# First attention: own logits and maxima of two head groups taken together, three score banks as one tile

## Chip, cores and metric

The kernel runs as one launch on the 8 cores of a Trainium2 chip. Four batches are shared out so that two cores work on one batch; they don't exchange data. The metric is the device time of the slowest core in microseconds (us). TensorE multiplies matrices, VectorE (DVE), ScalarE (ACT) and GpSimd (POOL) work elementwise, SyncE (SP) issues transfers. Each has its own queue and they meet at semaphores. TensorE writes its results to PSUM, which this stage uses as eight banks of 512 float32 columns on 128 partitions.

## What is computed

Two transformer layers in float32, each an attention and a feed-forward part with block-wise 4-bit rounding, under a modulated layer norm. The change touches the first attention of 32 heads of size 8 over 512 tokens, whose logits are corrected by a triangular solve:

```python
Mw = jnp.where(strict, jnp.einsum('bhtd,bhsd->bhts', wh, wh) * bh[..., None], 0.0)
rhs = jnp.where(strict, jnp.einsum('bhtd,bhjd->bhtj', wh, kh) * bh[..., None], 0.0)
Bmat = jax.scipy.linalg.solve_triangular(Mw + jnp.eye(t, dtype=Mw.dtype), rhs, lower=True)
qk = jnp.einsum('bhid,bhjd->bhij', qh, kh)
qw = jnp.where(incl, jnp.einsum('bhid,bhtd->bhit', qh, wh), 0.0)
logits = (qk - jnp.einsum('bhit,bhtj->bhij', qw, Bmat)) * SCALE
logits = jnp.where(incl, logits, -1e+30)
p = jax.nn.softmax(logits, axis=-1)
o = jnp.einsum('bhij,bhjd->bhid', p, vh)
```

## The kernel before

The program runs stage after stage: `start` (loads, projections), `sweep` (within chunks of 8 tokens), `path_attention`, the output projection, a feed-forward, the second attention, a second feed-forward. The change is in `path_attention`, but for the shape of `lg`, which `sweep` writes (L514).

`path_attention` works on 64 chunks of 8 tokens (`NCH`, `C`) and two head groups of 16 heads (`NG`), so on 128 pieces n = 2i + r of group r and chunk i; 16 heads x 8 tokens fill the 128 partitions. Piece n of chunk i has 8(i + 1) logits: 8i against earlier tokens, which TensorE computes as scores from the moved keys z, and 8 own ones, which `sweep` left in `lg`. The work of a pair of pieces is laid out by hand on each queue:

- **TensorE**, L751 to L764: `scores` of both pieces, then `turn` of the two pieces before them, then a block of `values` if one is due. `scores(n)` waits until z is copied (L699), multiplies z on for the next chunk into one of two banks `ps_z` (L703), waits for the exponential of piece n - 3, as the scores have three banks, `ps_s[n % 3]` (L708), and writes the scores (L711). z and scores of a piece use different quarters of the array and can run side by side. `turn` transposes the exponentials by up to four matmuls (L721). `values` of four chunks of one group (L738) comes three pieces behind the last of the four (L628), so for group 0 in the pair behind each fourth chunk and for group 1 one pair later.
- **VectorE**, L849 to L866: for each piece of the pair `largest`: a copy of the own logits behind the scores in the bank (L813), then the negated maximum of the bank (L815); then two copies of turned exponentials (L656); from the second half on two steps that round the feed-forward weights (L859); after every eighth chunk an extraction of two instructions (L821, L825).
- **ScalarE**, L777 to L788: two copies of z (L775), then for each piece the exponential with its sum (L787), which waits for the piece's maximum (L783).
- **GpSimd**: block diagonals for z and scores (L661), well ahead.

## Time and profile before

| | |
|---|---|
| runs, us | 475.06, 466.47, 476.29 (median 475.06) |
| profiled execution, us | 469.21 |
| its span (slowest core, core 5) | 467.2 |
| spans of the eight cores | 459.4 to 467.2 |
| mean granted TensorE clock | 0.879 (core 5) to 0.905 |
| busy on core 5 | TensorE 78%, VectorE 77%, ScalarE 40%, GpSimd 28% |
| the first attention's pairs | from 116.3 to 304 us |

### The profile page before, as it was taken

What the parts mean: (1) busy time and instruction counts of PE and PEld (TensorE: products, weight loads), DVE (VectorE), ACT (ScalarE), POOL (GpSimd) and SP (SyncE); (2) the same over time, 40 slices, a digit from 0 to 9 for tenths busy, and PEclk for the clock granted to TensorE, in tenths of its full rate; (3) what the DMA queues carried; (4) which work ended last, traced back from release to release, by engine and by line L of the source; (5) the groups of instructions that cost most, each with busy time, mean ns of one, the idle gap of its engine ahead of it and who ended that gap; (6) DMA issues with size and microseconds to landing.
All of it is one profiled execution on the core that took longest, in us unless ns stands there. A gap on an engine that the chain in (4) does not pass through costs nothing. (4 is left out here: it accounts for less than half of the span.)

```text
span 467.2 us, 7801 instructions; the slowest of 8 cores (459.4 to 467.2 us)
## 1 busy us (share of the span) xinstructions
PE 364.3 (78%) x2774; PEld 200.9 (43%) x2774; DVE 357.5 (77%) x793; ACT 187.3 (40%) x538; POOL 128.8 (28%) x156
## 2 busy tenths in 40 slices
PE   1757777656988889588889789865787998999785
PEld 0223344324555555344444444443463544555533
DVE  3779799998767789888899899777875555665475
ACT  1283000031756666353565555511310356566120
POOL 6970366652734323230322081001001000000000
PEclk9995599998557999887899999996878999999959
DMA  6910000000000000000000000000000000000000
GB/s 165 285 67 1 1 1 0 0 0 1 3 1 2 2 1 3 1 1 1 1 2 1 1 1 2 1 1 0 0 0 3 0 0 1 0 1 2 1 1 11
DMA packets 3753, 6.67 MB, mean 14 GB/s; under 512 B 1611, under 2 KB 2635, under 8 KB 3499
## 3 DMA queue, kind: packets, MB, share of 16 engines
q1 hardware_dynamic: 3603, 5.92, 4.4%
q0 software_dynamic: 112, 0.26, 0.3%
q8 instruction: 22, 0.36, 0.3%
q14 instruction: 16, 0.13, 0.1%
HBM read 6.05 MB, written 0.13 MB: 13 GB/s over the span
## 5 line engine op out<-in xcount | busy, mean ns | idle before, releaser
L711 PE MATMUL path_s<-keep_z,path_bdq 64*64 64x8 f32 (+62 forms) x504 | 80.9, 435 | 7.7 <-ACT keep_prob L787 7.5
L703 PE MATMUL path_z<-keep_z,path_bdh 64*64 64x8 f32 (+61 forms) x496 | 74.9, 429 | 3.8 <-DVE path_bdq L661 3.8
L787 ACT ACTIVATE keep_prob<-path_s,path_nmax 128x8 f32<-128x8 f32 (+42 forms) x128 | 61.1, 478 | 34.1 <-DVE path_nmax L815 32.5
L775 ACT COPY keep_z<-path_z 128x8 f32<-128x8 f32 (+61 forms) x124 | 43.5, 370 | 45.9 <-PE path_z L703 44.3
L661 POOL TENSOR_TENSOR path_bdh<-keep_seen,keep_same 128x256 f32<-128x256 f32 x31 | 27.4, 883 | 115.5 <-PE path_s L711 105.7
L815 DVE TENSOR_REDUCE path_nmax<-path_s 128x1 f32<-128x8 f32 (+42 forms) x128 | 54.9, 429 | 4.4
L656 DVE COPY keep_probT<-path_t 128x128 f32<-128x128 f32 (+3 forms) x128 | 56.5, 482 | 0.6 <-PE path_t L721 0.2
L721 PE MATMUL path_t<-keep_ident,keep_prob 128*128 128x128 f32 x320 | 54.5, 304 | 0.7 <-DVE keep_probT L656 0.7
L721 PEld LDWEIGHTS path_t<-keep_ident,keep_prob 128*128 128x128 f32 x320 | 36.3, 150 | 27.8 <-issue 14.5
L553 PE MATMUL sweep_v<-keep_probT,keep_same 128*128 128x512 f32 (+7 forms) x64 | 30.5, 606 | 19.2 <-DVE keep_probT L486 19.2
L738 PE MATMUL path_o<-keep_probT,keep_v 128*32 128x128 f32 (+3 forms) x640 | 29.4, 308 | 19.9 <-DVE keep_probT L656 19.9
L703 PEld LDWEIGHTS path_z<-keep_z,path_bdh 64*64 64x64 f32 x496 | 31.9, 158 | 30.0 <-issue 20.7
L813 DVE COPY path_s<-keep_lg 128x8 f32<-128x8 f32 x128 | 20.8, 162 | 24.1 <-PE path_s L711 23.3
L711 PEld LDWEIGHTS path_s<-keep_z,path_bdq 64*64 64x64 f32 x504 | 30.8, 157 | 16.8 <-ACT keep_prob L787 15.8
L738 PEld LDWEIGHTS path_o<-keep_probT,keep_v 128*32 128x32 f32 (+3 forms) x640 | 16.9, 118 | 30.0 <-DVE keep_probT L656 23.9
L1218 ACT ACTIVATE att_prob<-att_s,att_nmax 128x512 f32<-128x512 f32 x32 | 21.7, 683 | 19.8 <-DVE att_nmax L1268 19.8
L536 POOL TENSOR_TENSOR sweep_kprod<-keep_moved,keep_w 128x64 f32<-128x64 f32 (+6 forms) x14 | 18.9, 1347 | 34.1 <-SPq L479 17.1
L661 POOL TENSOR_TENSOR path_bdq<-keep_seen,keep_same 128x256 f32<-128x256 f32 x31 | 27.7, 895 | 0.0
L1268 DVE TENSOR_REDUCE att_nmax<-att_s 128x2 f32<-128x1024 f32 x16 | 19.5, 1221 | 8.8 <-PE att_s L1133 8.8
L523 ACT COPY keep_z<-keep_moved 128x512 f32<-128x512 f32 x4 | 4.1, 1135 | 52.7 <-DVE keep_moved L508 52.7
L787 ACT ACTIVATION_READ_ACCUMULATOR keep_prob<-path_s,path_nmax 128x1 f32 x128 | 24.9, 195 | 0.0
L553 PEld LDWEIGHTS sweep_v<-keep_probT,keep_same 128*128 128x128 f32 x64 | 11.7, 220 | 27.9 <-DVE keep_probT L486 20.2
(217 smaller groups left out, 631.3 us busy)
## 6 DMA issues: line engine op xcount, KB each, us to landing
keep_wqkvT<-in_wqkvT SPq DMA_DIRECT2D x1, 1536.0 KB
keep_wg<-in_wg SPq DMA_DIRECT2D x1, 704.0 KB
start_qkvb<-in_qkvb SPq DMA_DIRECT2D x1, 512.0 KB, 8.0
keep_b_v<-in_b_v SPq DMA_DIRECT2D x1, 512.0 KB
keep_woT<-in_woT SPq DMA_DIRECT2D x1, 512.0 KB
start_wmod<-in_wmod SPq DMA_DIRECT2D x2, 192.0 KB, 7.3
start_wmod<-in_wmod SPq DMA_DIRECT2D x1, 384.0 KB, 7.6
keep_wd<-in_wd SPq DMA_DIRECT2D x1, 352.0 KB
```

What stands on the lines that cost most here:

```text
L553: ins = nc.tensor.matmul(ps_v[g][:, lo:c0 + BANK, :].rearrange("p c n -> p (c n)"), keep["same"][:], prod[g][:, lo:c0 + BANK, :].rearrange ...
L656: nc.vector.tensor_copy(probT[r][kb % 2][:, 0:j, i % BCH, :], ps_t[n % 2][:, 0:j * P].rearrange("p (j f) -> p j f", f=P))\
L661: return eng.tensor_tensor(dst[:].rearrange("p c (h d) -> p c h d", d=HD), src[:, :, k * BCH:(k + 1) * BCH].rearrange("p d c -> p c d").un ...
L703: ins = nc.tensor.matmul(ps_z[n % 2][rows, 0:C * i], bdh[r][i // BCH % 2][rows, i % BCH, :], now[rows, :], start=True, stop=True)
L711: ins = nc.tensor.matmul(ps_s[n % 3][rows, 0:C * i], bdq[r][i // BCH % 2][heads, i % BCH, :], now[heads, :], start=True, stop=True)
L721: ins = nc.tensor.transpose(ps_t[n % 2][:, j * P:(j + 1) * P], prob[r][i % BCH][:, j * P:(j + 1) * P], keep["ident"][:])
L738: ins = nc.tensor.matmul(ps_o[q0:q0 + QH * HD, (r * OCH + at) * QH * C:(r * OCH + at + BCH) * QH * C] .rearrange("p (c f) -> p c f", c=BCH ...
L775: nc.scalar.copy(z[r][(i + 1) % 2][:, 0:C * i], ps_z[n % 2][:, 0:C * i]).then_inc(z_copied, 1)
L787: nc.scalar.activation(prob[r][i % BCH][:, 0:size(i)], ps_s[n % 3][:, 0:size(i)], ACT.Exp, bias=nmax[:, col:col + 1], accum_out=rsum[:, co ...
L813: nc.vector.tensor_copy(ps_s[n % 3][:, C * i:size(i)], lg[r][:, C * i:size(i)]).then_inc(own_in, 1)
L815: nc.vector.tensor_reduce(nmax[:, col:col + 1], ps_s[n % 3][:, 0:size(i)], AX_X, ALU.max, negate=True).then_inc(max_done, 1)
L1218: nc.scalar.activation(prob[n % 2][k][:], ps_s[n % 2][:, k, :], ACT.Exp, bias=nmax[:, n, k:k + 1], accum_out=rsum[:, n, k:k + 1]).then_inc ...
```

## The change

- The three score banks become one tile of three banks, the two logits tiles one tile.
- `largest` is called once for a chunk. It waits for the scores of both groups. Where the two banks of the chunk lie next to each other (i mod 3 = 0 or 2) it copies both groups' own logits by one instruction and takes both maxima by one. Otherwise (i mod 3 = 1: banks 2 and 0) it makes two copies and then two maxima, with one wait between.
- `max_done` counts chunks, so both exponentials of a chunk wait for both maxima.
- In chunks with i mod 3 = 1 group 1 goes first. Waits that relied on n - 2 being the same group's piece are written by position: TensorE's for z, a new one of ScalarE's z copy for scores, and those of the extraction.

The diff, with unchanged lines left out:

```diff
@@ sweep @@
-                    nc.vector.scalar_tensor_tensor(keep["lg"][g][:].rearrange("p (c i) -> p i c", i=C), last(keep["after"][:], NCH),
+                    nc.vector.scalar_tensor_tensor(keep["lg"][:, g, :].rearrange("p (c i) -> p i c", i=C), last(keep["after"][:], NCH),
@@ path_attention @@
-        ps_s = [m.ps(f"s{r}", [P, 512]) for r in range(3)]
+        ps_s = m.ps("s", [P, 3, 512])
...
-        order = [(r, i) for i in range(NCH) for r in range(NG)]
+        order = [(r, i) for i in range(NCH) for r in (range(NG - 1, -1, -1) if i % 3 == 1 else range(NG))]
...
-        extract_at = {pos[NG - 1, ob * OCH + OCH - 1] + LT + 2: ob for ob in range(NCH // OCH)}
+        extract_at = {NG * (ob * OCH + OCH) - 1 + LT + 2: ob for ob in range(NCH // OCH)}
@@ path_attention, TensorE, scores(n) @@
-                    if n and z_before(n - 1):
-
-                        pe.wait_ge(z_copied, z_before(n - 1))
+                    if i > 1:
+
+                        pe.wait_ge(z_copied, z_before(max(pos[r, i - 1], n - 2) + 1))
...
-                            ins = nc.tensor.matmul(ps_s[n % 3][rows, 0:C * i], bdq[r][i // BCH % 2][heads, i % BCH, :], now[heads, :],
+                            ins = nc.tensor.matmul(ps_s[rows, n % 3, 0:C * i], bdq[r][i // BCH % 2][heads, i % BCH, :], now[heads, :],
@@ path_attention, ScalarE @@
                         if i == 1:
                             act.wait_ge(keep["z_begun"], 2 * (r + 1))
-
+                        else:
+                            act.wait_ge(s_done, scores_through(pos[r, i - 1]))
                         nc.scalar.copy(z[r][(i + 1) % 2][:, 0:C * i], ps_z[n % 2][:, 0:C * i]).then_inc(z_copied, 1)
...
-                    act.wait_ge(max_done, n + 1)
+                    act.wait_ge(max_done, n // NG + 1)
...
-                    nc.scalar.activation(prob[r][i % BCH][:, 0:size(i)], ps_s[n % 3][:, 0:size(i)], ACT.Exp,
+                    nc.scalar.activation(prob[r][i % BCH][:, 0:size(i)], ps_s[:, n % 3, 0:size(i)], ACT.Exp,
@@ path_attention, VectorE @@
-                def largest(n):
-
-                    r, i = order[n]
-                    col = r * NCH + i
+                def largest(i):
+
                     if i:
-                        vec.wait_ge(s_done, scores_through(n))
-                    elif n >= 3:
-                        vec.wait_ge(exp_done, n - 2)
-                    nc.vector.tensor_copy(ps_s[n % 3][:, C * i:size(i)], lg[r][:, C * i:size(i)]).then_inc(own_in, 1)
-                    vec.wait_ge(own_in, n + 1)
-                    nc.vector.tensor_reduce(nmax[:, col:col + 1], ps_s[n % 3][:, 0:size(i)], AX_X, ALU.max,
-                                            negate=True).then_inc(max_done, 1)
+                        vec.wait_ge(s_done, scores_through(NG * i + NG - 1))
+                    first = min(pos[r, i] % 3 for r in range(NG))
+                    adjacent = abs(pos[0, i] % 3 - pos[1, i] % 3) == 1
+                    for r in range(1 if adjacent else NG):
+                        g = slice(r, NG if adjacent else r + 1)
+                        b = slice(first, first + NG) if adjacent else slice(pos[r, i] % 3, pos[r, i] % 3 + 1)
+                        copied = nc.vector.tensor_copy(ps_s[:, b, C * i:size(i)], lg[:, g, C * i:size(i)])
+                    copied.then_inc(own_in, 1)
+                    vec.wait_ge(own_in, i + 1)
+                    for r in range(1 if adjacent else NG):
+                        g = slice(r, NG if adjacent else r + 1)
+                        b = slice(first, first + NG) if adjacent else slice(pos[r, i] % 3, pos[r, i] % 3 + 1)
+                        found = nc.vector.tensor_reduce(nmax[:].rearrange("p (r n) -> p r n", r=NG)[:, g, i],
+                                                        ps_s[:, b, 0:size(i)], AX_X, ALU.max, negate=True)
+                    found.then_inc(max_done, 1)
...
-                    vec.wait_ge(pv_done, v_blocks.index((NG - 1, (ob + 1) * OCH // BCH - 1)) + 1)
+                    vec.wait_ge(pv_done, 1 + max(v_blocks.index((r, (ob + 1) * OCH // BCH - 1)) for r in range(NG)))
...
-                    for n in both:
-                        if n < S:
-                            largest(n)
+                    if pair < S:
+                        largest(pair // NG)
@@ program @@
-            keep["lg"] = [m.sb(f"lg{r}", [P, T]) for r in range(NG)]
+            keep["lg"] = m.sb("lg", [P, NG, T])
```

## Rows read from the trace of the kernel before

**Rows 1.** The page's first line: the profiled execution

```profile
span 467.2 us, 7801 instructions; the slowest of 8 cores (459.4 to 467.2 us)
```

**Rows 2.** Busy time by stage, stretch and its length first, then engine busy (instructions), granted clock

```profile
116.00:210.00 94.00, 79.53 (x1024) 47.04 (x1024) 74.70 (x263) 57.31 (x240) 37.37 (x44) 0.80 0.01 2
210.00:304.00 94.00, 80.69 (x866) 41.44 (x864) 83.02 (x187) 51.44 (x138) 22.67 (x26) 0.95 0.01 1
```

**Rows 3.** The page's costliest groups: busy, mean ns | idle before, releaser

```profile
L787 ACT ACTIVATE keep_prob<-path_s,path_nmax 128x8 f32<-128x8 f32 (+42 forms) x128 | 61.1, 478 | 34.1 <-DVE path_nmax L815 32.5
...
L813 DVE COPY path_s<-keep_lg 128x8 f32<-128x8 f32 x128 | 20.8, 162 | 24.1 <-PE path_s L711 23.3
```

**Rows 4.** Timeline of VectorE in pair 31: start, duration, engine, line, operation [idle before]

```profile
177.48 0.16 DVE L813 COPY path_s<-keep_lg 128x8 f32<-128x8 f32 x1
177.68 0.42 DVE L815 TENSOR_REDUCE path_nmax<-path_s 128x1 f32<-128x256 f32 x1
178.02 0.16 DVE L813 COPY path_s<-keep_lg 128x8 f32<-128x8 f32 x1
...
178.55 0.74 DVE L656 COPY keep_probT<-path_t 128x256 f32<-128x256 f32 x2
179.21 0.16 DVE L813 COPY path_s<-keep_lg 128x8 f32<-128x8 f32 x1
```

**Rows 5.** Single lines: count, duration ns min/median/max, first and last start, forms

```profile
L1268 DVE TENSOR_REDUCE att_nmax<-att_s x16: 1212/1224/1225, 378.9 to 428.0; 128x2 f32<-128x1024 f32 x16
...
L815 DVE TENSOR_REDUCE path_nmax<-path_s x128: 166/428/692, 116.5 to 303.4; 128x1 f32<-128x8 f32 x2, 128x1 f32<-128x16 f32 x2, 128x1 f32<-128x24 f32 x2, 128x1 f32<-128x32 f32 x2
...
L787 ACT ACTIVATE keep_prob<-path_s,path_nmax x128: 268/478/688, 116.7 to 304.2; 128x8 f32<-128x8 f32 x2, 128x16 f32<-128x16 f32 x2, 128x24 f32<-128x24 f32 x2, 128x32 f32<-128x32 f32 x2
```

**Rows 6.** Timeline of ScalarE and of TensorE in pair 31

```profile
178.13 0.47 ACT L787 ACTIVATE keep_prob<-path_s,path_nmax 128x256 f32<-128x256 f32 x1
...
179.13 0.64 ACT L775 COPY keep_z<-path_z 128x256 f32<-128x256 f32 x2
...
178.75 0.43 PE L711 MATMUL path_s<-keep_z,path_bdq 64*64 64x256 f32 x2
...
179.02 0.38 PE L711 MATMUL path_s<-keep_z,path_bdq 64*64 64x256 f32 x2
179.33 0.66 PE L721 MATMUL path_t<-keep_ident,keep_prob 128*128 128x128 f32 x4
```

**Rows 7.** Timeline of TensorE and VectorE around first values pair 36

```profile
195.76 1.66 PE L738 MATMUL path_o<-keep_probT,keep_v 128*32 128x128 f32 x24 [2.50 <-DVE keep_probT L656]
...
198.41 0.70 PE L711 MATMUL path_s<-keep_z,path_bdq 64*64 64x296 f32 x2
...
198.90 0.70 PE L711 MATMUL path_s<-keep_z,path_bdq 64*64 64x296 f32 x2
...
198.71 0.17 DVE L813 COPY path_s<-keep_lg 128x8 f32<-128x8 f32 x1 [1.43 <-PE path_s L711]
...
199.70 0.17 DVE L813 COPY path_s<-keep_lg 128x8 f32<-128x8 f32 x1 [0.31 <-PE path_s L711]
```

**Rows 8.** Timeline of TensorE: scores alone behind a wait, 448 columns

```profile
272.78 0.97 PE L711 MATMUL path_s<-keep_z,path_bdq 64*64 64x448 f32 x4 [0.23 <-ACT keep_prob L787]
```

**Rows 9.** Timeline of VectorE: where the first free pair begins

```profile
118.51 0.17 DVE L813 COPY path_s<-keep_lg 128x8 f32<-128x8 f32 x1
```

**Rows 10.** Timeline of VectorE: where pairs 35 and 36 begin

```profile
190.43 0.15 DVE L813 COPY path_s<-keep_lg 128x8 f32<-128x8 f32 x1
...
193.81 0.16 DVE L813 COPY path_s<-keep_lg 128x8 f32<-128x8 f32 x1
```

**Rows 11.** Busy time in stretches of 2 us, columns as in rows 2

```profile
142.00:144.00 2.00, 2.00 (x30) 1.14 (x22) 1.39 (x7) 1.53 (x7) 1.77 (x3) 0.50 0.00 0
...
146.00:148.00 2.00, 2.00 (x38) 1.34 (x35) 1.41 (x6) 1.37 (x6) 0.00 (x0) 0.84 0.03 8
...
194.00:196.00 2.00, 0.24 (x8) 0.27 (x12) 1.97 (x6) 1.17 (x4) 0.00 (x0) 0.60 0.00 0
```

## The prediction

> **What bounds the kernel now.** I read the core table and the page's first two parts, then the busy time by stage, then the costliest groups with what ended their idle time, and last the timeline of single pairs. The change touches one stage, the first attention: 64 pairs, one pair being chunk i of both head groups, between 116 and 304 us of a span of 467.2 us [rows 1, 2]. No engine fills this stage. In its first half VectorE is busy 74.7 of 94 us and TensorE 79.5, in its second half, where VectorE also rounds weights, 83.0 and 80.7 [rows 2]. So each pair has to be asked for itself what ends last. The page says where the give is: the exponential waited 32.5 us for a maximum, and the copy of own logits 23.3 us for scores [rows 3]; that copy is the first thing VectorE does in a pair.
>
> I number pairs from 0 and sort them by i modulo 4, since a block of values (L738) falls behind the turns of pairs 0 and 1 of each four:
> - free pairs (i mod 4 = 2 or 3): no values. Pair 31 is typical: copy 177.48, maximum 177.68, second copy 178.02, turned copies 178.55, next pair's copy 179.21, VectorE never idle, 1.73 us [rows 4].
> - first values pairs (0): values wait for a turned copy, TensorE stands idle, then VectorE waits for the first scores.
> - second values pairs (1): values run straight behind the turns; TensorE, or VectorE with the extraction, sets the length.
>
> **What the change removes.** One head now takes 0.54 us from copy to copy at 256 columns (177.48 to 178.02): the maximum starts 0.20 behind the copy and lasts 0.42, and the next instruction starts 0.08 before its end; two heads take 1.07 (to 178.55) [rows 4]. The merged copy has 16 elements in place of 8, taken at one copy's price. The merged maximum over 2x256 is one over 512 elements: 0.69 us. That two results instead of one cost nothing is seen in the second attention, where 128x2 out of 1024 takes 1.22 us, on the line that one-result reductions give (166 ns at 8 columns, 692 at 512, so 1.04 ns a column) [rows 5]. So merged: 0.20 + 0.69 - 0.08 = 0.81, saving 0.26 us of VectorE. Two banks lie side by side in pairs with i mod 3 = 0 or 2, 43 of 64. The other 21 run copy, copy, maximum, maximum with one wait for the copies in place of two. Two such copies in a row the trace doesn't show; between no overlap (0.16 apart) and an overlap of 0.08 I take the overlap, as the maximum and what follows it are the nearest rows: 0.08 + 0.20 + 2 x 0.34 = 0.96, saving 0.11 (0.03 at the other bound, 1.7 us over 21 pairs). In sum 43 x 0.26 + 21 x 0.11 = 13.5 us of VectorE.
>
> **What it ties together.** The merged copy waits for both heads' scores, and both exponentials for the merged maximum. There are three score banks: scores n need the exponential of n - 3, so the second scores of the next pair (2i+3) need the first exponential of this one (2i). Now that exponential needs only its own maximum. After the change: merged copy, merged maximum, exponential 2i, scores 2i+3, next merged copy. That is a closed chain, and no maximum of pair i+1 can start ahead of it. At 256 columns, full clock: 0.20 copy + 0.69 maximum + 0.03 (a maximum that ended at 178.10 let the exponential start at 178.13) + 0.62 (exponential start to scores start, 178.13 to 178.75) + 0.65 (both passes, 178.75 to 179.02 + 0.38) + 0.09 (estimate: scores at 198.90 + 0.70, the copy behind them at 199.70) = 2.28 us [rows 4 to 7]. It stretches with the columns: 2.08 ns each for the maximum, 0.83 for the exponential (268 ns at 8, 688 at 512) [rows 5], 1.67 for the scores (0.97 us at 448 columns [rows 8]), 4.58 together. At half clock scores take 0.49 + 0.70 = 1.19 us at 296 columns (198.41, 198.90 [rows 7]), with 3.33 ns a column.
>
> The Trainium skill, in its page "Perfetto Trace Analysis", section "Optimizing Tensor Performance", wants independent matmul groups to rotate through PSUM banks so that emptying one overlaps the next group's matmuls. The kernel before does that, and one reduction over two banks gives it up; by that rule the change loses, as the chain says.
>
> **Sum.**
> 1. Free pairs without weight steps, i = 2, 3, 6, 7 ... 30, 31, sixteen of them, the first from 118.51 [rows 9], the last from 177.48 [rows 4]: together 23.9 us now. Their chains (those to 15 at half clock) add up to 29.5: **+5.6**. VectorE's turned copies (0.7 us) don't cover the chain, so none of its saving counts here.
> 2. Free pairs of the second half, 34, 35, 38 ... 62, fifteen: weight steps fill VectorE. Pair 35 lasts 3.38 us [rows 10] without idle; its chain is 2.46, so it gains 0.26. Ten gain so, three are within 0.25 of nothing (-0.3 together), and pairs 59 and 62, without weight steps, wait for the chain (3.3 and 3.4 us against 2.7 and 2.8): -2.6 - 0.3 + 1.2 = **-1.7**.
> 3. First values pairs, fifteen: VectorE waits for second in place of first scores, two passes later: 1.67 ns a column (0.99 us at half clock: copies at 198.71 and 199.70, both waiting [rows 7]), less 0.26. That is nothing below pair 20, 0.1 at 28, 0.3 to 0.6 from 36 on: **+3.4**.
> 4. Second values pairs: nine are bound by VectorE (extraction or weight steps) and gain 0.26, the others are TensorE's own length: **-2.3**.
> 5. The 21 pairs that are not merged: 0.15 back each, **+3.1**.
> 6. The last pair's two exponentials start one maximum later: **+0.3**.
>
> Other edits are nothing. The reversed order (i mod 3 = 1) makes the first scores of two pairs in three wait for a z copy of the pair just before; in pair 31 that copy ends at 179.13 + 0.64 = 179.77, and the turns (from 179.33, 0.66 us) hide it till 179.95 or so [rows 6]. Were it bare by 0.1 us in 42 pairs, that would be 4 us; this goes to the upper end. ScalarE's added wait is for scores that TensorE has issued ahead of the z it copies. The logits tile of the sweep changes shape only.
>
> So 5.6 - 1.7 + 3.4 - 2.3 + 3.1 + 0.3 = +8.4. The clock comes on top: it stood at 0.5 until 146 us and fell to 0.5 again in three first values pairs, first after TensorE had stood 2.50 us [rows 7, 11]. Values and scores there took 195.76 to 199.70, 3.9 us, half of it the clock's, about 1.9 us a fall. Behind the change the exponential starts one head (0.57 us) later against VectorE, and the turns with it, and the pair is 0.26 shorter: the pause shrinks from 2.5 to about 1.7 us. As it shrinks by a third I take one fall of three as gone, -1.9; bounds are all three gone (-5.6) and two more (+3.8). The profiled execution took 469.2 us (467.2 of span and 2.0 around it): 469.2 + 8.4 - 1.9 = **475.7 us**. The median of the three runs shown is 475.1, 1.2% above the profiled one, the lowest 466.5; the sum is made against the profiled one.
>
> **Rivals.**
> - *VectorE's saving comes through.* If the second scores are always there when VectorE has ended its turned copies, 13.5 us go: 455.7 us. For it speaks the second half's 83 of 94 us; against it that the chain is longer than all but a few free pairs of the first half. A rule speaks for it: the Trainium skill, "VectorE: DVE Perf Modes", "Rules for kernel authors", wants few operations, whatever the semaphores. The fixed 0.26 us per merged head agrees with it.
> - *The clock rises later.* From 142 to 144 us TensorE was busy all the time at 0.5, and the rise came in 146 to 148 [rows 11]. The chain adds 0.35 us of pause to each free pair there (5.6 over sixteen), so the rise may wait for the longer turns of pair 20, four pairs later. At half clock two values pairs lose about 1.5 us each and two free pairs 0.3 each (estimates: turns, values and four passes take twice as long, as at 195.76): +3.6, and with no fall gone 469.2 + 8.4 + 3.6 = 481.2 us. It decides if the granted clock is still 0.5 after 155 us. This is the slower side.
> - *All three falls go.* 469.2 + 8.4 - 5.6 = 472.0 us.
>
> **Chances and range.** Forecast 0.49, saving through 0.07, later clock or further falls 0.29, all falls gone 0.15. A difference of 2%, 9.4 us, is about what a measurement of this kernel can tell from no change; the forecast's upper edge lies on it. Slower by over 2% (above 478.6): 0.29 and a seventh of the forecast's, 0.36; faster (below 459.8): 0.07; between: 0.57. The range runs from all falls gone with the chains 0.25 us shorter than worked out (468) to the later clock with the bare z copies (485.2, say 486); the likeliest alone spans 472 to 480.
>
> **What would show it.** The copy and the maximum come 85 times each in place of 128; a merged maximum at 256 columns takes 0.69 us. Right, if pair 31 lasts about 2.3 us from copy to copy, VectorE's idle time before the copies grows from 23 to some 45 us with scores named, and those scores in turn wait for the exponential in nearly every free pair of the first half. The second half should be within 3 us of its length. Wrong, if free pairs of the first half keep 1.7 us, or if the clock falls at other places.

## Result and profile after

The changed kernel takes 482.74 us (median of six runs, 480.49 to 488.49) against 466.81 us for the kernel before: ratio 1.030, 95% interval 1.024 to 1.036, so slower by 3.0%. The forecast was 475.7 us in a range of 468 to 486. The time lies in the range; the class that was called likeliest, within 2%, did not come.

The profiled execution took 481.19 us, with a span of 479.2 us on core 3. The page, its first lines and the costliest groups of the first attention (busy, mean ns of one, idle before and its releaser); they answer to [rows 1, 3], and line numbers have moved: L815 is the own copy, L821 the maximum, L788 the exponential.

```profile
span 479.2 us, 7837 instructions; the slowest of 8 cores (469.3 to 479.2 us)
...
PE 375.7 (78%) x2774; PEld 205.2 (43%) x2774; DVE 347.4 (72%) x707; ACT 182.5 (38%) x538; POOL 128.5 (27%) x156
...
L711 PE MATMUL path_s<-keep_z,path_bdq 64*64 64x8 f32 (+62 forms) x504 | 82.9, 432 | 12.5 <-ACT keep_prob L788 12.0
L788 ACT ACTIVATE keep_prob<-path_s,path_nmax 128x8 f32<-128x8 f32 (+42 forms) x128 | 60.1, 474 | 66.0 <-DVE path_nmax L821 65.6
...
L821 DVE TENSOR_REDUCE path_nmax<-path_s 128x2 f32<-128x16 f32 (+42 forms) x85 | 46.2, 564 | 2.2
...
L815 DVE COPY path_s<-keep_lg 128x16 f32<-128x16 f32 (+1 forms) x85 | 12.5, 169 | 41.2 <-PE path_s L711 41.0
...
L711 PEld LDWEIGHTS path_s<-keep_z,path_bdq 64*64 64x64 f32 x504 | 29.8, 151 | 24.7 <-ACT keep_prob L788 23.1
```

The two lines of scores on the page of before, with the same columns:

```profile
L711 PE MATMUL path_s<-keep_z,path_bdq 64*64 64x8 f32 (+62 forms) x504 | 80.9, 435 | 7.7 <-ACT keep_prob L787 7.5
...
L711 PEld LDWEIGHTS path_s<-keep_z,path_bdq 64*64 64x64 f32 x504 | 30.8, 157 | 16.8 <-ACT keep_prob L787 15.8
```

VectorE does less: 85 copies and 85 maxima in place of 128 each. But it now waits 41.0 us for scores ahead of a copy (23.3 before), the exponentials wait 65.6 us for a maximum (32.5), and the scores, on TensorE and its weight loads together, 12.0 + 23.1 = 35.1 us for an exponential (7.5 + 15.8 = 23.3 before). Copy waits for scores, scores for exponential, exponential for maximum: that is the ring of the prediction, on the page.

One turn of it, the timeline of pairs 30 (merged) and 31 (not merged); columns as in [rows 4]:

```profile
177.48 0.18 DVE L815 COPY path_s<-keep_lg 128x16 f32<-128x16 f32 x1 [0.65 <-PE path_s L711]
177.69 0.68 DVE L821 TENSOR_REDUCE path_nmax<-path_s 128x2 f32<-128x496 f32 x1
...
178.40 0.47 ACT L788 ACTIVATE keep_prob<-path_s,path_nmax 128x248 f32<-128x248 f32 x1 [0.67 <-DVE path_nmax L821]
...
179.01 0.64 PE L711 MATMUL path_s<-keep_z,path_bdq 64*64 64x248 f32 x4
...
179.70 0.24 DVE L815 COPY path_s<-keep_lg 128x8 f32<-128x8 f32 x2 [0.67 <-PE path_s L711]
179.97 0.76 DVE L821 TENSOR_REDUCE path_nmax<-path_s 128x1 f32<-128x256 f32 x2
180.64 0.74 DVE L656 COPY keep_probT<-path_t 128x256 f32<-128x256 f32 x2
...
182.08 0.18 DVE L815 COPY path_s<-keep_lg 128x16 f32<-128x16 f32 x1 [0.69 <-PE path_s L711]
```

Pair 30: copy to maximum 0.21, maximum 0.68, 0.03 to the exponential (178.40), 0.61 to the scores (179.01), 0.64 of passes, 0.05 to the next copy: 2.22 us. Pair 31 lasts 2.38, where it lasted 1.73 [rows 4]. VectorE stands idle 0.65 to 0.69 us in each.

The span by stage on the slowest cores, worked out from the first and last start of the lines that bound each stage, in us; the third column is the changed kernel in run e11 below:

| stage | before, core 5 | after, core 3 | e11, core 0 |
|---|---|---|---|
| up to the first own copy | 116.3 | 114.0 | 116.0 |
| 63 pairs, first own copy of pair 0 to that of pair 63 | 186.2 | 190.7 | 192.4 |
| from there to the divided heads | 10.3 | 10.2 | 10.3 |
| output projection and feed-forward | 47.1 | 46.5 | 49.3 |
| projections of the second attention | 19.0 | 20.6 | 18.0 |
| second attention, first to last maximum | 49.1 | 55.4 | 49.1 |
| its rest | 13.2 | 14.6 | 13.2 |
| second feed-forward, to the end | 26.0 | 27.1 | 26.4 |
| span | 467.2 | 479.2 | 474.8 |

So only part of the 12.0 us between the two profiles is in the stage that was changed: 4.5 in the pairs and nothing behind them (over all eight cores the pairs take 190.6 to 195.7 us, 185.6 to 187.0 before). The largest part stands in stages whose code is the same: 1.6 + 6.3 + 1.4 = 9.3 us around the second attention. The core table, and busy time with the granted clock (third number from the end) in stretches of core 3 and, the last line, of core 5:

```profile
core 2: 477.7 us, clock 0.872
core 3: 479.2 us, clock 0.865
core 4: 472.6 us, clock 0.895
core 5: 469.3 us, clock 0.898
```

```profile
142.00:144.00 2.00, 1.65 (x20) 0.83 (x18) 1.30 (x7) 1.19 (x7) 2.00 (x4) 1.00 0.01 4
...
192.00:194.00 2.00, 2.00 (x14) 1.22 (x13) 1.93 (x5) 1.01 (x5) 1.39 (x2) 0.50 0.00 0
...
200.00:202.00 2.00, 2.00 (x18) 0.74 (x16) 0.02 (x1) 0.41 (x1) 0.00 (x0) 0.50 0.00 0
212.00:214.00 2.00, 0.59 (x15) 0.38 (x16) 1.97 (x8) 0.84 (x3) 0.00 (x0) 1.00 0.02 4
...
230.00:232.00 2.00, 2.00 (x17) 0.56 (x10) 0.00 (x0) 0.50 (x2) 0.00 (x0) 0.50 0.04 8
...
386.00:400.00 14.00, 13.10 (x71) 6.97 (x71) 7.21 (x10) 7.75 (x20) 0.80 (x2) 0.81 0.00 1
...
386.00:400.00 14.00, 12.65 (x84) 6.87 (x82) 8.30 (x12) 8.08 (x21) 0.80 (x2) 1.00 0.00 1
```

Cores 2 and 3 went through the second attention at a granted clock of 0.81, the other six at 1.00, where that stage takes 49.1 us as before. Executions of the kernel before show such cores too, so a comparison of two executions has to look at this first; the six cores at 1.00 have spans of 469.3 to 473.8 us, where the kernel before has 459.4 to 467.2.

### The profile page after: what moved, and what is told of

The parts are those of the page before. It is cut to its first block and busy times, and to the rows that moved or that the text cites. A ratio compares the mean times of both kernels' runs of the same rounds, so it can differ in the third digit from the quotient of the medians.

```text
span 479.2 us, 7837 instructions; the slowest of 8 cores (469.3 to 479.2 us)
## 1 busy us (share of the span) xinstructions
PE 375.7 (78%) x2774; PEld 205.2 (43%) x2774; DVE 347.4 (72%) x707; ACT 182.5 (38%) x538; POOL 128.5 (27%) x156
## 5 line engine op out<-in xcount | busy, mean ns | idle before, releaser
L711 PE MATMUL path_s<-keep_z,path_bdq 64*64 64x8 f32 (+62 forms) x504 | 82.9, 432 | 12.5 <-ACT keep_prob L788 12.0
L788 ACT ACTIVATE keep_prob<-path_s,path_nmax 128x8 f32<-128x8 f32 (+42 forms) x128 | 60.1, 474 | 66.0 <-DVE path_nmax L821 65.6
L703 PE MATMUL path_z<-keep_z,path_bdh 64*64 64x8 f32 (+61 forms) x496 | 73.5, 421 | 3.8 <-DVE path_bdq L661 3.8
L776 ACT COPY keep_z<-path_z 128x8 f32<-128x8 f32 (+61 forms) x124 | 42.7, 373 | 23.9 <-PE path_z L703 22.8
L821 DVE TENSOR_REDUCE path_nmax<-path_s 128x2 f32<-128x16 f32 (+42 forms) x85 | 46.2, 564 | 2.2
L703 PEld LDWEIGHTS path_z<-keep_z,path_bdh 64*64 64x64 f32 x496 | 30.9, 154 | 29.5 <-issue 20.1
L815 DVE COPY path_s<-keep_lg 128x16 f32<-128x16 f32 (+1 forms) x85 | 12.5, 169 | 41.2 <-PE path_s L711 41.0
L738 PE MATMUL path_o<-keep_probT,keep_v 128*32 128x128 f32 (+3 forms) x640 | 27.4, 292 | 16.7 <-DVE keep_probT L656 16.7
L711 PEld LDWEIGHTS path_s<-keep_z,path_bdq 64*64 64x64 f32 x504 | 29.8, 151 | 24.7 <-ACT keep_prob L788 23.1
L738 PEld LDWEIGHTS path_o<-keep_probT,keep_v 128*32 128x32 f32 (+3 forms) x640 | 15.7, 111 | 26.0 <-DVE keep_probT L656 20.5
L788 ACT ACTIVATION_READ_ACCUMULATOR keep_prob<-path_s,path_nmax 128x1 f32 x128 | 25.3, 198 | 0.0
L1243 POOL COPY att_wide<-att_rinv 128x256 f32<-128x256 f32 x8 | 3.2, 400 | 81.2 <-DVE att_rinv L1278 73.9
```

Of the source, the lines that this page charges most:

```text
L703: ins = nc.tensor.matmul(ps_z[n % 2][rows, 0:C * i], bdh[r][i // BCH % 2][rows, i % BCH, :], now[rows, :], start=True, stop=True)
L711: ins = nc.tensor.matmul(ps_s[rows, n % 3, 0:C * i], bdq[r][i // BCH % 2][heads, i % BCH, :], now[heads, :], start=True, stop=True)
L738: ins = nc.tensor.matmul(ps_o[q0:q0 + QH * HD, (r * OCH + at) * QH * C:(r * OCH + at + BCH) * QH * C] .rearrange("p (c f) -> p c f", c=BCH ...
L776: nc.scalar.copy(z[r][(i + 1) % 2][:, 0:C * i], ps_z[n % 2][:, 0:C * i]).then_inc(z_copied, 1)
L788: nc.scalar.activation(prob[r][i % BCH][:, 0:size(i)], ps_s[:, n % 3, 0:size(i)], ACT.Exp, bias=nmax[:, col:col + 1], accum_out=rsum[:, co ...
L821: found = nc.vector.tensor_reduce(nmax[:].rearrange("p (r n) -> p r n", r=NG)[:, g, i], ps_s[:, b, 0:size(i)], AX_X, ALU.max, negate=True)
```

## Experiments

The theory: the loss in the stage is the ring, it comes from tying the two heads' banks, and VectorE's saving lies in its idle time. The rivals: the other edits (reversed order, moved waits) cost it; one of the two ties alone costs it; the clock does.

**e1: all edits but the merging.** Per head a copy behind its own scores and a maximum, each exponential behind its own maximum.

```diff
-                    act.wait_ge(max_done, n // NG + 1)
+                    act.wait_ge(max_done, max_needed(n))
...
+        def together(i):
+            return False
...
+        def exps_joined(i):
+            return together(i)
...
+                    wait_both = together(i)
...
+                    for n in pieces:
+                        if not copies_joined(i) and not together(i):
+                            if not wait_both and i:
+                                vec.wait_ge(s_done, scores_through(n))
+                            copy_own(i, *one(n))
+                        vec.wait_ge(own_in, own_needed(pieces[-1] if together(i) else n))
+                        find_max(i, *one(n))
```

The next ones switch these: `together` merges a chunk's instructions where the banks are neighbours, `wait_both` puts the wait for both scores ahead, `exps_joined` lets `max_needed` ask for both maxima.

> All edits of the change but one: a copy and a maximum for each head again, each with its own waits (scores of its own, exponential after its own maximum). The one tile of banks, the reversed order in a third of the chunks, the z waits by position and ScalarE's added wait stay. If the ring of merged maximum, exponential, scores and merged copy is what costs, this is the kernel before within 1%: about 467 us, ratio 0.99 to 1.01, pair 31 about 1.7 us. If the other edits cost (the reversed order, the z copy wait, ScalarE's wait), it stays near the changed kernel: 475 us or more, ratio 1.02 to 1.03.

Measured: 472.27 us, ratio 1.010 (1.007 to 1.013). The timeline of its pair 31:

```profile
176.07 0.16 DVE L834 COPY path_s<-keep_lg 128x8 f32<-128x8 f32 x1
...
177.80 0.16 DVE L834 COPY path_s<-keep_lg 128x8 f32<-128x8 f32 x1
```

1.73 us, and the sixteen free pairs of the first half take 23.9, both as before. There the reversed order and its z copies are hidden, as costed. The 1% is elsewhere: on the profiled core the second half's values pairs are 2.7 us longer (36.8 + 38.7 against 35.5 + 37.3), and all eight cores have the longer form of the later stages (19.0 us of projections, 26.0 of second feed-forward) that only two had before. The clock goes with it: from pair 36 on it fell to 0.50 in four pairs on seven of the cores, where before it was three on seven of the cores. Core 7 of e1, on which it fell in two, has pairs of 182.9 us, shorter than any core of the kernel before. Cores 3 and 4 stood at 0.50 for 17.1 us behind 150 us by the clock's records, as five cores of before did, and have 186.1 us, against 185.6 to 186.2 there. So at the same clock the other edits cost the pairs next to nothing; whether they bring the further falls stays open.

**e2: both ties, nothing merged.** As e1, but with both waits of the change.

```diff
-            return together(i)
+            return True
...
-                    wait_both = together(i)
+                    wait_both = True
```

> The waits of the change without its merging: four instructions as before (copy, maximum, copy, maximum), but the first copy waits for both heads' scores and both exponentials wait for both maxima, in every pair. Ring theory: the ring is longer than the changed kernel's by the 0.26 us that merging saves, pair 31 about 2.5 us, the sixteen free pairs of the first half 3 to 4 us more than in the changed kernel, VectorE's 13 us come back in the second half, so ratio 1.04 to 1.06. Rival, that the instruction over two banks is slow itself or hurts TensorE or ScalarE: without it the time falls back to the kernel before, ratio 1.00 to 1.01, pair 31 below 1.9 us.

Measured: 493.39 us (488.85 to 499.25), pair 31:

```profile
188.38 0.17 DVE L834 COPY path_s<-keep_lg 128x8 f32<-128x8 f32 x1 [0.67 <-PE path_s L738]
...
190.89 0.17 DVE L834 COPY path_s<-keep_lg 128x8 f32<-128x8 f32 x1 [0.69 <-PE path_s L738]
```

2.51 us, and 33.1 over the sixteen. The ties are the cost; merging gives part of it back (29.2).

**e9 and e10: one tie each.** e9 has only e2's second edit, the wait for both scores ahead of the first copy; e10 only its first, both maxima ahead of both exponentials.

> All edits but the merging, four instructions in the old order (copy, maximum, copy, maximum), each exponential behind its own maximum; only the wait for the scores of both groups is put ahead of the first copy. Ring theory: the chain copy 0.20, maximum 0.42, 0.03, 0.62, 0.65, 0.09 = 2.01 us in pair 31 (1.73 separate, 2.38 merged, 2.51 with both waits), the sixteen free pairs of the first half about 27 us (23.9 separate, 33.1 with both waits), the execution 471 to 473 us beside 467. Rival, that the wait for the second scores is what costs and the exponentials' wait nothing: pair 31 at 2.5 us and 33 us over the sixteen.

> The other wait alone: four instructions in the old order, each copy behind its own scores, but both exponentials behind both maxima. Ring theory: the ring now runs through the second copy and its maximum, 0.20 + 0.42 and the same rest: 2.01 us in pair 31, about 27 us over the sixteen free pairs, 471 to 473 us. Rival, that the exponentials' wait is what costs: pair 31 at 2.5 us, 33 us over the sixteen, and the kernel with the wait for scores alone at 1.73.

Measured: 487.49 us (two runs) and 484.61 us (three), where 471 to 473 was expected of both. In the profiled executions cores at 0.81 in the second attention again ended last; the stage tells the two apart. Pair 31 of e9, then of e10:

```profile
181.54 0.17 DVE L834 COPY path_s<-keep_lg 128x8 f32<-128x8 f32 x1
...
183.52 0.17 DVE L834 COPY path_s<-keep_lg 128x8 f32<-128x8 f32 x1 [0.15 <-PE path_s L738]
```

```profile
178.91 0.16 DVE L834 COPY path_s<-keep_lg 128x8 f32<-128x8 f32 x1
...
179.66 0.17 DVE L834 COPY path_s<-keep_lg 128x8 f32<-128x8 f32 x1
...
180.88 0.17 DVE L834 COPY path_s<-keep_lg 128x8 f32<-128x8 f32 x1
```

1.98 and 1.97 us (2.01 expected), 26.3 and 26.2 over the sixteen. Either tie closes a ring with one head's copy and maximum in it and costs about 2.4 us; both together put two heads into it and cost 9.2. In e10 it shows as the second copy held 0.75 us behind the first. In these pairs neither rival holds.

In the second half the two differ. The first values pairs there take 43.4 us in e9 and 33.5 in e10 (35.5 before). All pairs together take 187.1 to 187.8 us over the cores of e10 and 194.9 to 199.0 in e9, where before it was 185.6 to 187.0. So over the whole stage the wait for the second scores costs by far the more, and e9 missed its expected time there already. The clock goes with it: behind 150 us the cores of e9 stood at 0.50 for 17 to 31 us, those of e10 for 7 to 14, those of before for 14 to 21. What of the difference is the wait's own, no run separates.

**e3: copies merged, maxima single**, each with its own signal to its exponential.

```diff
         def together(i):
-            return False
+            return True
...
         def maxima_joined(i):
-            return together(i) and neighbours(i)
+            return False
...
         def exps_joined(i):
-            return together(i)
+            return False
```

> The copy merged as in the change (and waiting for both scores), the maxima one by one, each letting its own exponential go. Ring theory: the ring loses one head's maximum, at 256 columns 0.20 + 0.42 + 0.03 + 0.62 + 0.65 + 0.09 = 2.01 us in place of 2.28, VectorE pays 0.15 us more a pair than in the change; pair 31 about 2.0 us, first half's free pairs 3 to 4 us shorter together than in the changed kernel, ratio 1.01 to 1.02. Rival, that waiting for the second scores alone makes the loss: pair 31 stays at 2.3 us and the ratio at 1.03.

Measured: 471.71 us, ratio 1.008 (1.006 to 1.011). Its pair 31:

```profile
178.64 0.24 DVE L834 COPY path_s<-keep_lg 128x8 f32<-128x8 f32 x2 [0.35 <-PE path_s L738]
178.91 0.76 DVE L837 TENSOR_REDUCE path_nmax<-path_s 128x1 f32<-128x256 f32 x2
...
180.69 0.18 DVE L834 COPY path_s<-keep_lg 128x16 f32<-128x16 f32 x1 [0.36 <-PE path_s L738]
```

2.05 us, 27.0 over the sixteen: of the full change's loss there (29.2 - 23.9 = 5.3 us) two fifths, 2.2 us, go when an exponential waits for its own head's maximum alone; 3 to 4 us were expected. In the second half, where the copies wait for both scores as in e9, the first values pairs take 42.7 us on the profiled core, and all pairs together 185.6 to 192.3 over the cores.

**e4: merged only where VectorE is full**, pairs 34 to 59 but for second values pairs; of these, thirteen have neighbouring banks and are merged; the other seven are tied, where the expectation gave them waits of their own. The rest is as in e1.

```diff
         def together(i):
-            return False
+            return 34 <= i <= 59 and i % 4 != 1
```

> Merging only where VectorE never waits for scores: chunks 34 to 59 without those behind a first values pair (i mod 4 = 1) and those whose banks are apart, 13 chunks; all others with an instruction a head and their own waits. Ring theory: no ring in the first half, and in these pairs VectorE's rounding steps are longer than the ring, so each merged chunk gives its 0.26 us: 13 x 0.26 = 3.4 us, about 463.5 us against 466.8, ratio 0.985 to 0.998. Rival, that the coupled waits cost in every pair or that freed time is lost again at the next wait for scores: ratio 1.00 to 1.01.

Measured: 478.07 us, ratio 1.022 (1.017 to 1.027). In the profile cores 0 and 1 ran the second attention at 0.81 (55.4 us) and ended at 473.3 and 473.9; the other six ended at 458.0 to 465.3, with pairs of 180.6 to 184.3 us. So the stage is 1 to 5 us shorter than on the median core of before (185.7), and the time did not show it. Most of that stands in the first values pairs of the second half, 31.7 us on the profiled core against 35.5. The clock was at 0.50 for less time as well (3 to 14 us behind 150 us, 14 to 21 before), and no run separates that from the saved instructions.

**e5 and e6: is VectorE idle time there to be used?** 26 of the 54 weight steps of the second half are moved into the first half, one to a free pair and two to a first values pair: in the changed kernel (e5) and in e1 (e6).

```diff
+                slots = [i for i in range(6, NCH // 2) if i % 4 > 1 or i > 7 and i % 4 == 0 for _ in range(1 if i % 4 else 2)]
+                slots += range(NCH // 2, NCH - 4)
```

> The changed kernel with the 54 rounding steps of VectorE moved: 26 of them into the first half (one in each free pair from 6 on, two in each first values pair from 8 on), one a pair from 32 to 59 in place of two. Ring theory: free pairs of the first half are held by the ring (2.2 to 2.4 us near pair 30) with some 0.7 us of VectorE idle in each, so steps of 0.6 us there cost almost nothing, the second half loses 15 us of VectorE work and falls back on the ring and TensorE: the pairs take about 183 us from first to last copy in place of 190.7. Rival, that VectorE is the bound in the first half too: its free pairs grow by the steps (+8 us) and the stage stays at 188 or more.

> The same moved rounding steps with an instruction a head and own waits (as in the run with all edits but the merging). Ring theory: no ring here, VectorE has no slack in free pairs (1.73 us of work in 1.73 us at pair 31), so its free pairs of the first half grow by the step, together some 8 us; the steps in first values pairs are hidden; the second half loses up to 15 us: about 180 us for the pairs against 186 to 189. Rival, that slack in the first half has nothing to do with the merging: free pairs of the first half don't grow, 175 us or less.

Measured: 473.78 us (463.79 to 476.22) and 468.35 us (467.33 to 475.09). In the profiled executions no core fell to 0.81:

```profile
span 461.9 us, 7837 instructions; the slowest of 8 cores (456.0 to 461.9 us)
```

```profile
span 466.6 us, 7923 instructions; the slowest of 8 cores (461.0 to 466.6 us)
```

Fourteen steps more in the free pairs of the first half cost the changed kernel 0.7 us (29.2 to 29.9) and the separate one 7.1 (23.9 to 31.0). That shows where the saving went: into idle time that the ring leaves on VectorE. Given work, it is worth having: the pairs take 179.3 to 180.2 us in e5 (183 expected) and 181.0 to 186.2 in e6 (180 expected). The clock has part in that: in e5 it stayed at 1.00 from its rise to the last pair on seven of the eight cores, where behind 150 us it stood at 0.50 for 11 to 21 us in e6 and for 10 to 21 in the changed kernel. The comparison of the first half's free pairs doesn't hang on that.

**e7 and e12: the version to beat both.** e4 with twelve steps moved into first values pairs 8 to 28, two to each.

```diff
+                slots = [i for i in range(8, NCH // 2, 4) for _ in range(2)]
+                slots += [i for i in range(NCH // 2, NCH - 4) for _ in range(2 if i > 33 and i % 4 > 1 else 1)]
```

> Merged only in 13 chunks from 34 on as in the run before, and 12 rounding steps moved into the six first values pairs 8 to 28, where VectorE waits 1.0 to 1.5 us for scores. Theory: these steps cost nothing there and take 12 x 0.57 = 7 us of VectorE out of the second half, where TensorE gives back perhaps 5: pairs about 177 us against 181.4 with merging alone and 186.2 before; total about 456 us where TensorE's clock in the second attention is full. Rival: TensorE or the values bound the second half already, 180 us or more.

> Merged only in thirteen second-half pairs, with twelve of the weight steps in first values pairs of the first half; the candidate to beat both kernels. If its pairs' 178 to 182 us (186.5 before) carry to the end: 462 to 465 us beside 467, ratio 0.988 to 0.995, in executions in which all cores keep the full clock; 470 to 474 us, ratio above 1, where two cores lose it in the second attention.

Measured: 471.13 us in e7 (463.24 in the profiled execution, which kept the clock, to 474.21), whose pairs take 177.5 to 181.4 us on the eight cores, above the 177 expected; in e12, the same kernel, 462.24 us (461.67 to 463.57), ratio 0.985 (0.980 to 0.991). The page of e12 begins:

```profile
span 459.8 us, 7897 instructions; the slowest of 8 cores (454.1 to 459.8 us)
```

Pairs of 177.6 to 180.5 us against 185.6 to 187.0 before. So it beats the kernel before by about 1.5%, in executions that keep the clock; as far as mean clocks tell, all six of e12 did, but of e7's four only the profiled one.

**e8: is it the idle matmuls ahead of the second attention?** Three matmuls without use, which keep TensorE busy there, are left out of the changed kernel.

```diff
-                stay_awake(nc, keep, ps_t[0], 3)
```

> The changed kernel without the three idle matmuls of 512 columns that keep TensorE's clock up at the start of the second attention. In the changed kernel's profile cores 2 and 3 were granted 0.81 from 366 us on, within some microseconds of that attention's projections, and held it to the end, 9.6 us longer than on the six other cores. If entering the projections at full clock on all cores brings the 0.81 about, it is gone here: second attention 49.1 us on every core, total about 473 us with 1 us more in the projections. If it has nothing to do with it: two or more cores at 55.4 us again, total 480 us or more. The pairs of the first attention are untouched in both: 190.7 us.

Measured: 486.46 us (480.81 to 490.88). The profiled execution has 49.1 us on all cores, but four of the six ended with two or four cores at 480 to 488 us and mean clocks of 0.840 to 0.862. Leaving the idle matmuls out doesn't take the low clock away, as far as mean clocks tell.

**e11: the changed kernel again**, unchanged, beside the kernel before.

> The changed kernel as it is, beside the kernel before in the same minutes, for the part of the loss that is not in the pairs. If the lowered clock of two cores in the second attention comes with the change (all six executions so far had cores over 476 us), nearly all executions have a pair of cores some 9 us longer than the rest and the time is 480 to 484 us, ratio 1.02 to 1.035. If it came by chance in those, most executions end at 472 to 476 us, where the other cores stand, ratio about 1.013.

Measured: 485.74 us (477.09 to 486.83), ratio 1.033 (1.019 to 1.048). In five of six executions cores in pairs had mean clocks of 0.844 to 0.864 and, but for one pair, ended at 479 to 485 us; in the sixth none did:

```profile
core 0: 474.8 us, clock 0.889
core 1: 471.1 us, clock 0.895
...
core 7: 474.4 us, clock 0.892
```

That execution took 477.09 us. The kernel before, run beside it, took 466.71 to 472.46 us where no pair of cores was low (four executions, median 468.9): 8 us less, or 1.7%. That is one execution. Among the first six of the change there is another in which no core's mean clock was under 0.886; it took 480.49 us, and no trace of it was kept. The low clock was as frequent as in those six, five times, but the kernel before had it in the same minutes in seven executions of eleven. Whether the change makes it more frequent stays open.

## Why the prediction was right, and where not

**Right, the ring.** All links of the prediction's closed chain are in the timeline, with 2.22 us in pair 30 (2.28 less 8 columns at 4.58 ns: 2.24) and 2.38 in pair 31, not merged (2.28 + 0.15 = 2.43). The scores (their weight loads) wait for the exponential in twelve of the sixteen free pairs of the first half, from pair 7 on in all but pair 11. e2, e3, e9 and e10 move the ring by its own terms to 2.51, 2.05, 1.98 and 1.97.

**Right, the prices.** A merged maximum over 2 x 248 columns takes 0.68 us (0.67 by the line), the merged copy 0.18, the pair's two heads 0.81 us from copy to turned copies (177.48 to 178.29), and two copies and two maxima 0.94 (179.70 to 180.64; 0.96 forecast). The price taken for two copies in a row, the overlap of 0.08, is what they do (0.24 for both).

**The sum, term by term**, profiled cores, before to after in us; the forecast of each kind with its share of term 5 (0.15 a pair not merged, five of each kind and six of the second values pairs); pairs 0 and 1 are counted with the values pairs:

| term | forecast | measured |
|---|---|---|
| 1 free pairs, first half | +5.6 + 0.75 | 23.9 to 29.2: +5.3 |
| 2 free pairs, second half | -1.7 + 0.75 | 50.4 to 51.1: +0.7 |
| 3 first values pairs, less one clock fall | +3.4 + 0.75 - 1.9 | 54.8 to 57.6: +2.8 |
| 4 second values pairs | -2.3 + 0.9 | 57.0 to 52.8: -4.2 |
| 6 behind the last pair | +0.3 | 10.3 to 10.2: -0.1 |
| sum | +6.5 | +4.5 |

Terms 2 to 4 missed by 1.7, 0.6 and 2.8 us and nearly cancel: pairs of the second half hand delays on (pair 35 went from 3.38 to 4.25, 36 from 4.90 to 5.47, 37 from 4.14 to 2.92), and a price for each kind alone doesn't see that. The second half as a whole went from 123.2 to 122.6 us, within the 3 us named. Term 1 came out 1.0 us under its forecast, and 0.7 of that is a slip in the sum: with the prediction's own terms, 2.28 us at the 256 columns of pair 31 and less by the columns before it, the sixteen chains come to 28.8 us, and not 29.5, which takes each pair with the columns of the next. e11's core 0 has 192.4 us of pairs, 6.2 more than before.

**The step that failed: the sum ends with the last pair.** "The last pair's two exponentials start one maximum later: +0.3" is its last term, and everything behind was carried over from the profile of before. Behind it the table of stages shows +9.3 us on core 3 around the second attention, at a granted clock of 0.81, and feed-forwards that come out longer by a few us on some cores (in e11, core 0: 49.3 against 47.1, and 26.4 against 26.0, partly made good by 18.0 against 19.0). With no core at 0.81 the same kernel took 477.09 us, 1.4 above the forecast, and in the other execution without a core at a low mean clock 480.49, 4.8 above. So the forecast comes near for the work of the change and misses the time of the program. That 482.74 us lies in the stated range is luck: the range's upper end and the chance of 0.36 for slower came from the first attention, from later clock and bare z copies, and on core 3, which ended last, neither came. "Other edits are nothing" holds in the first half; e1 puts an upper bound of 1.3% on them in the whole program.

**The clock inside the stage: the size about right, the places and the reason not.** On core 3 the rise was no later: 1.00 at 142 to 144 us, where it was 0.50 before [rows 11]. There were three falls again. Those of pairs 36 and 44 stayed (0.50 at 200 and 230 us), that of pair 40 went (1.00 at 212 to 216), and a new one came in pair 34 (0.50 at 192 to 194), where scores had stood 2.05 us for an exponential. That the clock falls at other places was one of the prediction's own signs of being wrong. In all it stood at 0.50 for 10.2 us behind 150 us, by the clock's records, against 17.1 on core 5 before, so one fall of three less is near the mark in size.

The rival of a later clock is false on core 3, but not everywhere. On core 7, and in e11 on core 0, the clock rose in time and then fell again at 154 us, to 0.50 until 161 and 165 us, in pairs 19 to 21, around the pair 20 that the rival names. Busy time and granted clock of e11's core 0:

```profile
154.00:156.00 2.00, 1.83 (x10) 0.96 (x8) 1.26 (x5) 1.15 (x7) 2.00 (x3) 0.59 0.00 0
...
162.00:164.00 2.00, 2.00 (x20) 1.16 (x14) 1.35 (x6) 1.05 (x5) 0.00 (x0) 0.50 0.00 0
```

The first half's pairs take 70.5 and 71.4 us there against 68.1 on core 3, so 2.4 and 3.3 us more, where the rival had +3.6.

The reason given for the falls was the pause of TensorE ahead of the values. It did shrink, from 2.50 to 1.91 us in pair 36 and from 2.15 to 1.41 in pair 40 (1.7 forecast). But the pause alone doesn't decide: in the kernel before TensorE stood 2.42 us in pair 52 and kept 1.00, and 1.85 us in pair 44 and fell. The timeline of e10 shows the values of pair 36, and its busy time in stretches of 2 us the clock there:

```profile
197.87 0.99 PE L765 MATMUL path_o<-keep_probT,keep_v 128*32 128x128 f32 x24 [2.69 <-DVE keep_probT L683]
```

```profile
196.00:198.00 2.00, 0.13 (x5) 0.16 (x9) 1.93 (x7) 0.82 (x3) 0.00 (x0) 1.00 0.00 0
198.00:200.00 2.00, 2.00 (x41) 0.96 (x36) 1.70 (x5) 0.68 (x3) 0.00 (x0) 1.00 0.00 0
```

TensorE stood 2.69 us, longer than before, and kept 1.00; e9 stood 2.71 us there and read 0.50 from 200 to 206. What tells them apart wasn't found.

**The rival that the saving comes through** is false, and e5 and e6 show why: busy time of VectorE fell by 357.5 - 347.4 = 10.1 us, and the time it saves stands idle ahead of the copies. The rule of the Trainium skill, "VectorE: DVE Perf Modes", section "Rules for kernel authors", to keep operations few, buys VectorE time (0.26 us a merged pair, as measured) and no kernel time here; with that time filled, in e5, the pairs take 179.3 to 180.2 us in place of 190.6 to 195.7. The Trainium skill's "Perfetto Trace Analysis", section "Optimizing Tensor Performance", on rotating matmul groups through PSUM banks, agrees: e2, which ties the banks and merges nothing, loses 9.2 us over sixteen pairs.

## What to carry to other kernels

One instruction over two buffers of a ring ties their producers and their consumers: work out the ring with both in it (here 2.3 us against 1.7) before counting the saved instruction, and merge only where the engine that is relieved has no idle time. If the relieved engine then waits, give it work from a stretch where it is full: moving 26 steps took some 11 us off the changed kernel's pairs (e5), part of it by a clock that no longer fell. And when a program's time moves more than its changed stage, lay the stages side by side by core and read the granted clock of each before looking for a cause in the change.

## Not expected of the hardware

The granted clock took a level of 0.81 for a long stretch with TensorE busy: in the changed kernel cores 2 and 3 fell from 1.00 at 360 to 364 us to 0.81 at 368, both in the same 4 us of their spans, while cores 0 and 1 kept 1.00; the second attention then took 55.4 in place of 49.1 us. The Trainium skill, "TensorE: Matmul & The Clock Gate", section "Seeing it yourself", tells of a peak-current limit at 13/16 of the clock for a whole die. The level agrees with these rows; that a whole die falls does not, as here it was two cores of four (in e10's profiled execution it was cores 4 to 7, a whole die, with 55.4 us each).

Single instructions of VectorE took longer while GpSimd worked. Two weight steps of the changed kernel on VectorE, and GpSimd beside them:

```profile
194.51 1.11 DVE L105 TENSOR_TENSOR path_xn<-path_xn,path_grid 88x512 f32<-88x512 f32 x1
195.65 1.23 DVE L107 TENSOR_TENSOR path_xn<-path_xn,path_grid 88x512 f32<-88x512 f32 x1
```

```profile
194.23 0.85 POOL L661 TENSOR_TENSOR path_bdh<-keep_seen,keep_same 128x256 f32<-128x256 f32 x1
195.03 1.30 POOL L661 TENSOR_TENSOR path_bdq<-keep_seen,keep_same 128x256 f32<-128x256 f32 x1
```

In the kernel before the same two take 0.68 and 0.69 us, with GpSimd idle. The delay of 1.0 us is most of pair 35's longer time, and so part of term 2 (in e11, where core 0 kept a clock of 1.00 there, the pair takes 4.14 us): a saving that moves work on one engine can move it beside another.
